# Relation weights of the first node stage: four scalings on ScalarE and wide sums on GpSimd in place of multiply-adds on VectorE

### What is the reference?

```python
hb = jnp.einsum('nd,bdo->bno', h, basis)          # 4 bases, each 512x512
coef = comp[etypes]                               # 8 relations x 4 coefficients
m = sum(coef[:, b, None] * hb[b][src] for b in range(4))
agg = jax.ops.segment_sum(m * norm[:, None], dst, num_segments=n)
out = agg + bias + h @ loop_w
```

### What does the change do?

In the first node stage ScalarE scales all four bases, two chunks (128x1024) at once, and GpSimd does the three sums over two chunks; rounding and low part are two chunks wide too. VectorE has no part in it any more there. The second node stage keeps the old way. For the target comparison GpSimd only copies 3 columns, and TensorE spreads each with a column of stride zero as the stationary matrix and the identity as the moving one. The first of the eight iterations is written out ahead of the loop, and the second half of each relation's sums, rounding and low part falls into the next iteration; for the last relation, into steps 0 to 3 of the last eight tiles.

```diff
+        wide = [ring[:, 2 * h:2 * h + 2, 0:D] for ring in (msgs, gring[:, 2:4, :, :].rearrange("p s g d -> p (s g) d"))
+                for h in range(2)]
...
+        scale_wide_at = {0: (0, 1), 1: (0, 3), 2: (0, 0), 3: (0, 2), 4: (1, 1), 5: (1, 3), 6: (1, 0), 7: (1, 2)}
+        round_wide_at = {6: 0, 2: -1}
+        sum_wide_at = {3: (0, 0), 4: (0, 1), 5: (0, 2), 7: (1, 0), 0: (-1, 1), 1: (-1, 2)}
+        low_wide_at = {7: 0, 3: -1}
...
+            def combine_wide(i, k):
+
+                if k in sum_wide_at and weighing(i, sum_wide_at[k][0]):
+                    part, stage = sum_wide_at[k]
+                    m = 2 * (i - 1) + part
+                    if stage < 2:
+                        hold(bases_scaled, 4 * m + (3, 4)[stage])
+                        pool.tensor_tensor(wide[2 * stage], wide[2 * stage], wide[2 * stage + 1], ALU.add)\
+                            .then_inc(bases_added, 2)
+                    else:
+                        hold(bases_added, 4 * m + 4)
+                        hold(rel_free, 2 * m + 2)
+                        pool.tensor_tensor(combined[:, :, :], wide[0], wide[2], ALU.add).then_inc(rel_summed, 2)
+                if k in low_wide_at and weighing(i, low_wide_at[k]):
+                    m = 2 * (i - 1) + low_wide_at[k]
+                    hold(rel_high, 2 * m + 2)
...
+                    pool.tensor_copy(staged[:, h, :], rec[:, 1, bass.ds(SG * n, SG)]).then_inc(spread, 1)
...
-                    dst = rec[:, 1, bass.ds(SG * (2 * (i - 1) + h), SG)].unsqueeze(2).to_broadcast([P, SG, P])
-                    pool.tensor_tensor(diag[h], ident[:, :].unsqueeze(1).to_broadcast([P, SG, P]), dst, ALU.mult)\
-                        .then_inc(spread, 1)
-
-            with pool.Fori(1, R + 1) as i:
...
+            for k in range(U):
+                weigh(1, k)
+            with pool.Fori(2, R + 1) as i:
                 for k in range(U):
-                    compare(i, k)
-                    combine(0, i, k)
-
+                    weigh(i, k)
+            for k in range(HALF + 2):
+                weigh(R + 1, k)
...
+            def scale_wide(i, part, b):
+
+                m = 2 * (i - 1) + part
...
+                sc.activation(wide[b], basis[:, b, HALF * part:HALF * (part + 1), :], ACT.Copy,
+                              scale=comp[0][:, bass.ds((i - 1) * B + b, 1)]).then_inc(bases_scaled, 1)
...
+            def round_wide(i, part):
...
+                sc.activation(rel_w[:, bass.ds(where, HALF * D)].rearrange("p (c d) -> p c d", c=HALF),
+                              combined[:, :, :], ACT.Copy).then_inc(rel_high, 2)
...
-                if pp is not Z and not isinstance(i, int) and k in scale_at[pp.number]:
-                    add_bases(pp.number, i, scale_at[pp.number][k])
-                if pp is A and not isinstance(i, int):
+                if pp is C and not isinstance(i, int) and k in scale_at:
+                    add_bases(i, scale_at[k])
+                if pp is A and 0 <= k < U and weighing(i, 0):
                     compare(i, k)
                     cross(i, k)
...
-                    pe.matmul(psS[:, h, 0:SG * P], ones[:, :], diag[h].rearrange("p t j -> p (t j)"),
-                              start=True, stop=True).then_inc(spread_pe, 1)
+                    for j in range(SG):
+                        last = pe.matmul(psS[:, h, j * P:(j + 1) * P],
+                                         staged[:, h, j:j + 1].to_broadcast([P, P]), ident[:, :],
+                                         start=True, stop=True)
+                    last.then_inc(spread_pe, 1)
```

More of the change, by code:

```diff
@@ L29, in inside, with steps @@
     return not isinstance(t, int) or 0 <= t < count
-def steps(eng, tiles, unroll, lead, step, tail=0, before_last=None, after_last=None):
+def steps(eng, tiles, unroll, lead, step, tail=0, before_last=None, after_last=None, first=1):
     for k in range(-lead, unroll):
         step(0, k)
-    with eng.Fori(1, tiles // unroll - 1) as i:
+    for i in range(1, first):
+        for k in range(unroll):
+            step(i, k)
+    with eng.Fori(first, tiles // unroll - 1) as i:
         for k in range(unroll):
@@ L352, in gnn_kernel @@
         assert 2 * SG * R == ET
-        diag = [edge_ring[:, b * SG * P:(b + 1) * SG * P].rearrange("p (t j) -> p t j", t=SG) for b in range(2)]
+        staged = norm_sum.rearrange("p q g -> p (q g)")[:, 0:2 * SG].rearrange("p (h j) -> p h j", h=2)
         earlier = edge_ring[:, 2 * SG * P:(2 * SG + 1) * P]
@@ L416, in gnn_kernel, with weighing @@
         term = [[msgs[:, 2 * b + h, 0:D] for h in range(2)] for b in range(2)]
+        wide = [ring[:, 2 * h:2 * h + 2, 0:D] for ring in (msgs, gring[:, 2:4, :, :].rearrange("p s g d -> p (s g) d"))
+                for h in range(2)]
         raw = [gring[:, 2 * n:2 * n + 2, :, :].rearrange("p s g d -> p (s g) d")[:, :, 0:D] for n in range(2)]
[L421 to L424, removed]
+        scale_at = {0: 0, 1: 1, 3: 2, 5: 3}
+        sum_at = {1: 0, 2: 1, 4: 2, 6: 3}
+        round_at = {2: 0, 3: 1, 5: 2, 7: 3}
+        low_at = {2: 0, 4: 1, 6: 2, 7: 3}
+        LAST = NT // U - 1
+        assert LAST == R + 1
+        HALF = KC // 2
+        scale_wide_at = {0: (0, 1), 1: (0, 3), 2: (0, 0), 3: (0, 2), 4: (1, 1), 5: (1, 3), 6: (1, 0), 7: (1, 2)}
+        round_wide_at = {6: 0, 2: -1}
+        sum_wide_at = {3: (0, 0), 4: (0, 1), 5: (0, 2), 7: (1, 0), 0: (-1, 1), 1: (-1, 2)}
+        low_wide_at = {7: 0, 3: -1}
+        def weighing(i, part):
+            return not isinstance(i, int) or (1 <= i <= R if part >= 0 else 2 <= i <= R + 1)
         block = ctx.enter_context(nc.Block())
@@ L644, in _, with combine @@
             pool.sem_inc(rel_free, 2)
-            def combine(layer, i, k):
+            def combine(i, k):
                 at = (i - 1) * (2 * KC * D)
-                if k in sum_at[layer]:
-                    kc = sum_at[layer][k]
-                    n = BLOCKS * layer + (i - 1) * KC + kc
+                if k in sum_at:
+                    kc = sum_at[k]
+                    n = BLOCKS + (i - 1) * KC + kc
                     hold(bases_added, 2 * n + 2)
@@ L655, in combine @@
                         .then_inc(rel_summed, 1)
-                if k in low_at[layer]:
-                    kc = low_at[layer][k]
-                    n = BLOCKS * layer + (i - 1) * KC + kc
+                if k in low_at:
+                    kc = low_at[k]
+                    n = BLOCKS + (i - 1) * KC + kc
                     hold(rel_high, n + 1)
@@ L661, in combine @@
                                        rel_w[:, bass.ds(at + kc * D, D)], ALU.subtract).then_inc(rel_free, 1)
-            def compare(i, k):
-                if k in (3, 6):
-                    h = (k - 3) // 3
+            def combine_wide(i, k):
[13 more added lines that the diff above has]
+                    hold(rel_high, 2 * m + 2)
+                    where = (i - 1) * (2 * KC * D) if low_wide_at[k] >= 0 else (i - 2) * (2 * KC * D) + HALF * D
+                    pool.tensor_tensor(rel_w[:, bass.ds(where + KC * D, HALF * D)]
+                                       .rearrange("p (c d) -> p c d", c=HALF), combined[:, :, :],
+                                       rel_w[:, bass.ds(where, HALF * D)].rearrange("p (c d) -> p c d", c=HALF),
+                                       ALU.subtract).then_inc(rel_free, 2)
+            def compare(i, k):
+                if k in (0, 3):
+                    h = k // 3
+                    n = 2 * (i - 1) + h
+                    if not isinstance(n, int) or n >= 2:
+                        hold(spread_pe, n - 1)
+                    pool.tensor_copy(staged[:, h, :], rec[:, 1, bass.ds(SG * n, SG)]).then_inc(spread, 1)
+                if k in (2, 5):
+                    h = (k - 2) // 3
                     n = 2 * (i - 1) + h
@@ L673, in compare, with weigh @@
                         .then_inc(lower_done, 1)
-                if k in (0, 3):
-                    h = k // 3
-                    dst = rec[:, 1, bass.ds(SG * (2 * (i - 1) + h), SG)].unsqueeze(2).to_broadcast([P, SG, P])
-                    pool.tensor_tensor(diag[h], ident[:, :].unsqueeze(1).to_broadcast([P, SG, P]), dst, ALU.mult)\
-                        .then_inc(spread, 1)
-            with pool.Fori(1, R + 1) as i:
+            def weigh(i, k):
+                if not isinstance(i, int) or i <= R:
+                    compare(i, k)
+                combine_wide(i, k)
+            for k in range(U):
+                weigh(1, k)
+            with pool.Fori(2, R + 1) as i:
                 for k in range(U):
-                    compare(i, k)
-                    combine(0, i, k)
+                    weigh(i, k)
+            for k in range(HALF + 2):
+                weigh(R + 1, k)
             pool.wait_ge(graph_ready, 2)
@@ L705, in step_c @@
                 if not isinstance(i, int):
-                    combine(1, i, k)
+                    combine(i, k)
                 if k % GT == 1 and k > 0:
```

(89 more changed lines are left out.)

### What does the profiler show before the change?

The page is one execution under the profiler, slowest core; times in us unless marked ns, Lnnn a source line. Parts: engine busy times, 40 slices in busy tenths (PEclk is TensorE's granted clock), DMA queues, the critical chain, the costliest instruction groups (busy, mean ns, idle before and its releaser), DMA issues.

```text
span 1405.4 us, 26185 instructions
## 1 busy us (share of the span) xinstructions
PE 1201.6 (85%) x6332; PEld 623.5 (44%) x6333; DVE 993.6 (71%) x2163; ACT 808.2 (58%) x1417; POOL 850.4 (61%) x725
## 2 busy tenths in 40 slices
PE   4988898898999866999999999999255539999997
PEld 4644444444444433545555444445022215555553
DVE  8888888887777622788888576665466617777774
ACT  3556666656666541444444355555365628888885
POOL 0144444443666634677777566664488747888886
PEclk9999999999999997999999999999687759999998
DMA  8766665677888765778877677776599975888872
GB/s 279 247 215 205 196 211 199 214 242 201 167 162 165 164 96 149 245 234 250 248 242 242 213 129 135 128 132 87 120 179 214 187 174 179 252 262 256 261 250 89
DMA packets 120983, 274.75 MB, mean 195 GB/s; under 512 B 12945, under 2 KB 12945, under 8 KB 120927
## 3 DMA queue, kind: packets, MB, share of 16 engines
q1 hardware_dynamic: 90462, 202.50, 45.3%
q0 software_dynamic: 30464, 71.58, 28.4%
HBM read 152.37 MB, written 121.66 MB: 195 GB/s over the span
## 4 chain that ended last, share of the span: by engine, by line
PE 41%; issue 16%; DMA 15%; DVE 11%; POOL 8%; ACT 6%; DVEq 1%; SPq 1%; ACTq 1%; POOLq 0%
PE psZ L1401 32%; DMA acc<-edge_ring,index 7%; DMA acc<-oring 4%; PE psT L1439 4%; DVE edge_ring L1186 3%; POOL acc L738 2%; POOL combined L654 2%; DMA xring<-acc,edge_ring 2%; PE psZ L1485 2%; POOL acc L629 2%; ACT edge_ring L808 2%; DVE oring L1260 2%; PE psT L1473 2%; ACT edge_ring L869 1%; PE psS L1389 1%
## 5 line engine op out<-in xcount | busy, mean ns | idle before, releaser
L1401 PE MATMUL psZ<-node_w,actT 128*128 128x512 f16 x2880 | 669.4, 383 | 24.0 <-DVE actT L1219 16.5
L1401 PEld LDWEIGHTS psZ<-node_w,actT 128*128 128x128 f16 x2880 | 281.2, 99 | 324.5 <-issue 29.6
L793 ACT ACTIVATE actT<-psT 128x512 f16<-128x512 f32 x336 | 199.2, 593 | 256.8 <-PE psT L1439 233.9
L1219 DVE TENSOR_TENSOR actT<-psT,actT 128x512 f16<-128x512 f32 x256 | 176.0, 687 | 199.6 <-ACT actT L793 199.3
L1401 PE MATMUL psZ<-rel_w,actT 128*128 x1152 | 266.0, 381 | 13.1 <-issue 6.8
L629 POOL DMA_INDIRECT acc<-edge_ring,index x96 | 158.0, 1646 | 143.1 <-ACT edge_ring L869 74.8
L1401 PEld LDWEIGHTS psZ<-rel_w,actT 128*128 128x128 f16 x1152 | 111.1, 98 | 131.2 <-issue 21.4
L654 POOL TENSOR_TENSOR combined<-edge_ring 128x512 f32<-128x512 f32 x64 | 81.2, 1269 | 118.1 <-DVE edge_ring L1186 118.1
L1186 DVE SCALAR_TENSOR_TENSOR edge_ring<-basis,comp,edge_ring 128x512 f32<-128x512 f32 x128 | 139.1, 1127 | 8.5 <-ACT edge_ring L808 8.2
L869 ACT ACTIVATE edge_ring<-psZ 128x512 f32<-128x512 f32 x96 | 57.3, 597 | 137.2 <-PE psZ L1485 72.7
L1509 PE MATMUL psZ<-combined,basis 128*128 128x512 f16 x160 | 53.8, 497 | 61.7 <-DVE combined L1312 45.3
(11 more groups left out here) (174 smaller groups left out, 1871.0 us busy)
## 6 DMA issues: line engine op xcount, KB each, us to landing
rel_w<-acc SPq DMA_DIRECT2D x60, 516.0 KB, 4.3
acc<-zeros SPq DMA_DIRECT2D x41, 516.0 KB, 4.8
acc<-oring SPq DMA_DIRECT2D x40, 516.0 KB, 5.5
acc<-oring SPq DMA_DIRECT2D x40, 512.0 KB, 2.8
xring<-acc SPq DMA_DIRECT2D x40, 512.0 KB
xring<-in_x SPq DMA_DIRECT2D x40, 448.0 KB
gring<-in_x SPq DMA_DIRECT2D x40, 448.0 KB
gring<-acc SPq DMA_DIRECT2D x20, 516.0 KB, 5.1
```

Of the source, the lines that this page charges most:

```text
L793: sc.activation(actT[:, k % 2, 0, :], psT[:, k % 2, :], ACT.Relu if pp is C else ACT.Copy)\
L1219: ins = v.tensor_tensor(actT[:, s, 1, :], psT[:, s, :], actT[:, s, 0, :], ALU.subtract)
L1401: last = pe.matmul(psZ[:, k % ZS, :], actT[:, s, part, c * P:(c + 1) * P], weights(half, c), start=(c == 0 and part == 0 and half == 0), s ...
```

### What were the times without the change?

| what | us |
|---|---|
| time, median of 3 runs (1407.05 to 1409.6) | 1407.57 |
| the profiled execution: its time / its span | 1407.34 / 1405.4 |
| stretch 150 to 200 us: busy PE / DVE / ACT / POOL of 50.00 | 47.02 / 43.48 / 31.48 / 22.39 |
| same stretch: granted TensorE clock | 0.97 |
| stretch 80 to 320 us, PE idle ahead of L1401 / of L1439 | 16.2 / 10.8 |
| same stretch, mean of one: GpSimd low part L660 / ScalarE rounding L815 | 1.157 / 0.630 |
| same stretch, mean of one: DVE L1208, L1065 | 0.440, 0.393 |
| pace of a tile in the last eight, outside the loop (chain of waits, 307.11 to 310.13) | 3.02 |

### What was expected?

All four engines were put at 21 to 26 us an iteration, with coupling remaining: 28.3 us expected, 8 times 1.9 or 15 us gained, less 3 us at the stage's end. Predicted 1395.5 us, range 1379 to 1413.

### Did it help?

Faster: a run takes 1.4% less time than it did.

The kernel takes 1388.58 us (median of 4 runs, 1387.34 to 1390.44) against 1407.73 us (4 runs): ratio 0.986, 95% interval 0.9845 to 0.9875, so 19.15 us less. The profiled execution took 1389.81 us, its span is 1388.0 us.

A forecast was written before the change was run, and what follows sets the result against it.

The forecast's parts named there:

- VectorE is relieved, and that shortens the iteration: First node stage's loop: eight multiply-adds of 0.75 us, 6.0 us an iteration, leave VectorE; iteration forecast at 28.3 instead of 30.2 us.
- VectorE, 87% busy, is what TensorE waits for: Loop before the change: TensorE waited 2.02 us for VectorE's low part in an iteration of 30.2 us.
- about 1 us of TensorE for each spread: Target comparison in the loop: two spreads of about 1 us on top of eight tiles' 24.2 us; TensorE needs some 26.
- coupling remains: Loop after the change: engines still wait for each other, with all four at 21 to 26 us; 28.3 us an iteration expected.
- Small instructions of VectorE with two operands in SBUF wait about 1 us each for GpSimd: Seven an iteration, waits up to 2.4 us, 7 us instead of 2; VectorE ends at some 25 to 26 us.
- the 4 us to be won: Loop before: iteration time beyond TensorE's some 26 us, put down to coupling: its 2.02 us wait and slower matmuls after it.
- ScalarE at 24, GpSimd at 21 to 22, TensorE at 26 us: Loads per loop iteration: ScalarE about 3.5 us more for wide scalings, GpSimd up from 13 us, TensorE for tiles and spreads.
- The hand-over to the edge stage costs 3 us: End of node stage: last relation's second half delays GpSimd's first edge gathers about three steps, 9 us; 3 us charged.
- The way to the slower side: Loop: GpSimd holds VectorE, wide scalings delay ScalarE's copies; 31 us an iteration, 5 us hand-over, about 1419 us; slower overall 0.21.

### Why was the prediction right in direction and too small in size?

The kernel became 19.15 us faster (1407.73 to 1388.58 us); 12 us had been forecast, with a range that held the time. **The main cause:** the eight multiply-adds of the base sums left VectorE, and the target comparison moved one step earlier, so that the first node stage's loop runs close to TensorE's pace: 27.11 us an iteration with TensorE busy 26.2, instead of 30.24. The two parts in us an iteration, each measured:

| | comparison old | comparison new |
|---|---|---|
| sums old (multiply-adds on VectorE) | 30.24 | 29.27 |
| sums new (ScalarE and GpSimd) | 34.08 | 27.11 |

The 34.08 us was taken at a granted clock of 0.90; at 0.95 the same kernel took 32.81. The width of the scalings and sums (two chunks at once) and their new places in the lists were not tried apart from the move itself.

- *VectorE is relieved, and that shortens the iteration.* Right, on a condition that the prediction did not name. With the new comparison in place, moving the sums saves 2.16 us. Giving VectorE eight statistics in place of the eight multiply-adds, in the same steps, which wait for nobody, returns 1.89 of them (29.00 us an iteration, whole kernel at 0.9967 of before). There VectorE is busy 27.81 of 29.00 us, with the old sums and the new comparison 27.38 of 29.27: nearly full in both. Half of the added work costs only 0.41 us, since TensorE sets the pace by then.
- *VectorE, 87% busy, is what TensorE waits for.* Incomplete. With 25.65 us of work on VectorE the changed kernel took 27.52 us, with 27.81 it took 29.00. What the kernel before had on top is the late comparison: moving it alone saves 0.97 us.
- *Of the comparison, about 1 us of TensorE for each spread was counted, and nothing for its new steps.* This step missed. With the new sums and the whole old comparison the kernel was 1.45% slower than before; with the new spread and only the old steps it was 1.08% slower, at 32.3 us an iteration. In the old steps, in the first of these two kernels, a small instruction of VectorE fell beside GpSimd's low part (2.04 us) and another beside the next sum (1.52 us). ScalarE then stood 4.71 us and TensorE 4.23 us, and TensorE's next twelve matmuls took 5.08 instead of 2.75 us; in the second it stood 3.58 us in the same way. The runs show the steps as the cause; this path is read from the rows of the two traces, and no run tests it by itself.
- *All four engines lie between 21 and 26 us, coupling remains, and the iteration takes 28.3.* This is the term of the sum that was mis-sized: 2.3 us were left above TensorE's 26, and 0.9 was measured (27.11 less 26.2). With the comparison in its old steps TensorE's idle time was 3.9 us an iteration with the new spread and 5.0 with the old one, so that what had no term, the earlier steps, made the difference.
- *Small instructions of VectorE with two operands in SBUF wait about 1 us each for GpSimd, 7 us instead of 2.* Right in kind, too dear. They took 0.649 us (four an iteration) and 0.925 us (three): 5.4 us in all, against 2.9 before, so 2.4 us more and not 5. VectorE ended at 23.5 us, not at 25 to 26. That is the smaller part of the miss: with four statistics put on VectorE, which made it 25.65 us as forecast, the iteration took 27.52 us and still not 28.3. That an instruction which meets one of GpSimd's ends with it is as the Trainium skill has it in "SBUF — State Buffer", section "SBUF: two separate sides": of a VectorE instruction with two SBUF inputs and a GpSimd one that reads SBUF, whichever starts first gets the pair of ports that they share "for the whole instruction". The trace agrees: with the sums moved and the comparison left as it was, an instruction of 128x2 elements took 1.52 us and ended 0.01 us after GpSimd's sum.
- *TensorE's 2.02 us of idle time and the matmuls at the lower clock after it (4.44 instead of 2.75 us) are a part of the 4 us to be won.* The clock was not: iterations of before at a granted clock of 0.94, where part of the matmuls ran at the lower of the two levels (1.2 instead of 2.4 GHz), took 30.24 us just as those at 1.00. TensorE stood idle less by what it ran longer. With the new sums and the comparison in its old steps it did count: an iteration at 0.90 took 1.2 us longer than one at 0.95.
- *ScalarE at 24, GpSimd at 21 to 22, TensorE at 26 us.* 21.6, 20.3 and 26.2 were measured. A wide scaling took 1.135 us (1.2 estimated); ScalarE's base was summed too high, for it was busy 18.4 us before and not 20.5.
- *The hand-over to the edge stage costs 3 us, for the gathers come late.* Its size was right, 3.4 us; its reason mostly not. The gathers did come 9.5 us later in the step after the loop than before, close to the 9 forecast. VectorE waited 1.04 us for the first gather, but 3 us more than before for GpSimd's last sums in the small instructions that work out the targets, and TensorE stood 2.56 us for it. That the size came out is luck in part.
- *The way to the slower side, GpSimd's long instructions holding VectorE and ScalarE's wide scalings delaying its copies, with 31 us an iteration,* did not come in the change. Its first half did, at 31.75 to 34.08 us, as soon as the comparison stayed in its old steps.

The sums and the comparison account for 8 times 3.13, 25 us; the hand-over gave back 3.4. The rest, about 2.5 us to the medians, is not traced to a cause.

### What carries over to other kernels?

Work that moves to another engine changes what runs beside what: look for the short instructions of the relieved engine that will fall beside the new long ones, and move them in the same edit, as one half alone made this kernel 1.45% slower. A long wait at the head of a list need not be the cause: look whether what stands behind it was ready. To tell an engine's load from its waits, put the same time back as work that waits for nobody. Price small instructions of VectorE with two operands in SBUF by how long GpSimd's instructions beside them run.

### What did the runs show of the hardware?

- A column of stride zero as the stationary matrix spread 3 columns in 6 instructions of TensorE, 0.83 to 0.93 us, where the diagonal and the matrix of ones took 0.81 us on TensorE and 0.83 us on GpSimd; GpSimd's copy takes 0.19 us.
- ScalarE scales 128x1024 in 1.135 us and 128x512 in 0.709 us, so doubling the width saved 0.28 us on two; GpSimd's sum saved 0.17 us (2.37 against twice 1.27), its low part 0.18 us (2.13 against twice 1.157).
- A tensor_scalar of 128x24 elements on VectorE beside GpSimd's sum took 2.23 us and ended 0.03 us after it; the next one, with the sum over, took 0.24 us.
- In the changed kernel with the comparison in its old steps TensorE stood 3.58 us, and its next twelve matmuls took 5.22 us instead of 2.75. Iterations at a granted clock of 0.95 took 31.75 us there, at 0.90 32.96.
